# Another order of calls on TensorE: 32-bit work and 16-bit work in longer stretches

## Chip, cores and metric

The kernel runs on one Trainium2 chip, on all 8 cores at once, one sequence of the batch on each. Nothing is exchanged between cores. The metric is the time of the slowest core in device microseconds; lower is better. The profile shows one execution, on its slowest core.

## The reference

One layer with adaptive layer norm: a gated delta-rule attention, then a mixture of experts, each behind a modulated layer norm and a gate. The change touches the attention alone. Cut to what matters of it (16 key heads of 128, two value heads to each, 256 tokens a sequence):

```python
h = layernorm(x) * (1 + ca) + sa
qkv, z = h @ W_qkv.T, h @ W_z.T
beta = sigmoid(h @ W_b.T)
decay = exp(-softplus(h @ W_a.T + dt_bias) * exp(A_log))
q, k, v = split(causal_conv(qkv, conv_w, taps=4))
k = k / max(norm(k), 1e-12)
def step(state, t):                       # one token after the other
    delta = (v_t - k_t @ state) * b_t
    state = state * d_t + outer(k_t, delta)
    return state, q_t @ state
y = (rmsnorm(o) * norm_w * silu(z)) @ W_out.T
x = x + ga * y
```

The experts follow: a router, 16 routed experts and a shared one.

## The kernel before

The attention of a core runs over 8 **units** of two key heads (four value heads); the 256 tokens are two **chunks** of 128. Instead of stepping through tokens, each unit solves a triangular system for each chunk: it builds a 128x128 matrix from the products of keys and the decays, inverts it approximately by doubling block sizes (levels 2, 4, 8, 16, 32, 64) in 16-bit, and refines the solution twice with 32-bit residuals.

On TensorE the work is written as a list of calls. Each call waits for its inputs and for its PSUM bank, and then issues a few matmuls:

- 32-bit calls: `project` (lines 401 to 406: six matmuls of 128x256, the weights split in a high and a low part, `Wh` and `Wl`; each step k, q, v0, v1, z0, z1 has two of these calls, b = 0 and 1, and only b = 0 waits), `turn` (420) and `turn_outputs` (531), transposes of four 128x128 blocks; `gram` (444), `residual` and `outputs` (both by the helper at 451), `state` (509), `read_state` (517) and `project_outputs` (542). The trace shows a 32-bit matmul of these last six as two instructions, so that two matmuls in the code are x4 there.
- 16-bit calls: `start_inverse` (451), `level` (465), `update` (475 and 478), `solve` (496), `spread_decay` (432), all with f16 or bf16 operands, and `keep_busy` (361), which multiplies zeros and is filler: its results are never read.

VectorE runs the convolutions (three passes, `convolve`, line 1509), the masks of a level (`level`, 1578), the scan of the decays (`scan`, 1530), the residuals (1585), gating (1621) and the gates at the end. ScalarE splits the weights' high parts (971, 1074) and copies banks out. GpSimd makes the low parts (1374), adds identities (1382) and normalises outputs. SyncE issues the loads. Every engine works through its own list in order; only semaphores tie the lists together.

The lists are written out by hand for the first units and the last, with a loop for the regular **turns** between them: on TensorE `for i in range(4, 8)`, four turns of 67 calls, in each of which projections of unit i-1 and i, levels of i-2 and i-1, solutions of i-3 and i-2 and output projections of i-4 and i-3 are interleaved. The list alone sets the order; there is no scheduler. Eight PSUM banks are shared by name (`BANK_ORDER`): a call that fills a bank waits until the step before it in that bank has been read. With the attention's end all engines meet, and the experts' part begins with an order of its own.

Of the kernel before, what the change touches and what calls it, by code (L numbers as in the profile page):

```python
# [111 lines left out]
def attention_phase(nc, k, ins):  # L112
# [6 lines left out]
    with ExitStack() as ctx:  # L119
# [46 lines left out]
        S = sb("S", [P, 2, 2 * DV])  # L166
# [190 lines left out]
        def _(pe):  # L357
# [224 lines left out]
            keep_busy(3, "k", 0)  # L582
# [20 lines left out]
            keep_busy(1, "Xt1", 0)  # L603
# [3 lines left out]
            project(0, "z1", 1)  # L607
            start_inverse(0, 1)
            start_inverse(0, 0)
            project(0, "v1", 0)  # L610
            project(0, "v1", 1)
            level(0, 2, 1)
            level(0, 2, 0)
            turn(0, "V0t")
            update(0, 2, 1)
            update(0, 2, 0)
            project(1, "k", 0)
            project(1, "k", 1)
            level(0, 4, 0)
            level(0, 4, 1)  # L620
            keep_busy(1, "Y0_0", 0)
            turn(0, "V1t")
            update(0, 4, 1)
            update(0, 4, 0)
            spread_decay(1, 0)
            keep_busy(1, "Y0_0", 0)
            level(0, 8, 0)
            keep_busy(2, "Y0_0", 0)
# [4 lines left out]
            level(0, 8, 1)  # L633
            turn(1, "Kt")
            keep_busy(1, "Y0_0", 0)
            update(0, 8, 1)
            update(0, 16, 0)
            keep_busy(2, "Y0_0", 0)
            level(0, 16, 1)
            keep_busy(2, "Y0_0", 0)  # L640
# [4 lines left out]
            project(1, "z0", 1)  # L645
            level(0, 32, 1)
            turn(1, "Kback")
            spread_decay(1, 1)
            update(0, 32, 0)
            gram(1, 0)  # L650
            update(0, 32, 1)
            gram(1, 1)
            level(0, 64, 1)
            level(0, 64, 0)
# [5 lines left out]
            project(1, "z1", 1)  # L660
            solve(0, 0, 0)
            start_inverse(1, 1)
            start_inverse(1, 0)
            project(1, "v1", 0)
            level(1, 2, 1)
            project(1, "v1", 1)
            level(1, 2, 0)
            residual(0, 1, 0)
            turn(1, "V0t")
            update(1, 2, 0)  # L670
            solve(0, 1, 0)
            update(1, 2, 1)
            project(2, "k", 0)
            residual(0, 2, 0)
            level(1, 4, 0)
            turn(1, "V1t")
# [3 lines left out]
            spread_decay(2, 0)  # L680
            update(1, 4, 0)
            update(1, 4, 1)
            state(0)
            level(1, 8, 1)
            project(2, "q", 0)
            level(1, 8, 0)
# [4 lines left out]
            read_state(0, "QS")  # L691
            level(1, 16, 0)
            turn(2, "Kt")
            solve(0, 0, 1)
            update(1, 16, 0)
            level(1, 16, 1)
            residual(0, 1, 1)
            level(1, 32, 0)
            project(2, "z0", 0)
            update(1, 16, 1)  # L700
            project(2, "z0", 1)
            outputs(0, 0)
            level(1, 32, 1)
            turn(2, "Kback")
            spread_decay(2, 1)
            update(1, 32, 0)
            solve(0, 1, 1)
            update(1, 32, 1)
            gram(2, 0)
            gram(2, 1)  # L710
            level(1, 64, 0)
            residual(0, 2, 1)
            project(2, "v0", 0)
            project(2, "v0", 1)
            solve(0, 2, 1)
            update(1, 64, 0)
            level(1, 64, 1)
            project(2, "z1", 0)
            project(2, "z1", 1)
            start_inverse(2, 0)  # L720
            update(1, 64, 1)
            outputs(0, 1)
            level(2, 2, 0)
            start_inverse(2, 1)
            solve(1, 0, 0)
# [3 lines left out]
            turn(2, "V0t")  # L729
            update(2, 2, 0)  # L730
            turn_outputs(0, 0)
            level(2, 2, 1)
            solve(1, 1, 0)
            project(3, "k", 0)
            update(2, 2, 1)
            project(3, "k", 1)
            level(2, 4, 0)
            level(2, 4, 1)
# [14 lines left out]
            for i in range(4, 8):  # L753
                project(i - 1, "q", 1)
                update(i - 2, 8, 1)
                read_state(i - 3, "KS")
                project_outputs(i - 4, 0, 1)
                level(i - 2, 16, 0)
                level(i - 2, 16, 1)
                read_state(i - 3, "QS")  # L760
                turn(i - 1, "Kt")
                solve(i - 3, 0, 1)
                update(i - 2, 16, 1)
                project_outputs(i - 4, 1, 0)
# [9 lines left out]
                solve(i - 3, 1, 1)  # L774
                update(i - 2, 32, 0)
                update(i - 2, 32, 1)
                gram(i - 1, 0)
                residual(i - 3, 2, 1)
                level(i - 2, 64, 1)
                gram(i - 1, 1)  # L780
                project(i - 1, "v0", 0)
                project(i - 1, "v0", 1)
                level(i - 2, 64, 0)
                solve(i - 3, 2, 1)
                update(i - 2, 64, 1)
                project(i - 1, "z1", 0)
                update(i - 2, 64, 0)
                project(i - 1, "z1", 1)
                solve(i - 2, 0, 0)
                outputs(i - 3, 1)  # L790
                start_inverse(i - 1, 0)
                start_inverse(i - 1, 1)
                project(i - 1, "v1", 0)
                residual(i - 2, 1, 0)
                level(i - 1, 2, 1)
                level(i - 1, 2, 0)
                project(i - 1, "v1", 1)
                turn(i - 1, "V0t")
                project_outputs(i - 4, 1, 1)
                update(i - 1, 2, 1)  # L800
                solve(i - 2, 1, 0)
                project(i, "k", 0)
                update(i - 1, 2, 0)
                residual(i - 2, 2, 0)
                turn_outputs(i - 3, 0)
                level(i - 1, 4, 0)
                level(i - 1, 4, 1)
                turn(i - 1, "V1t")
                solve(i - 2, 2, 0)
                project(i, "k", 1)  # L810
                turn_outputs(i - 3, 1)
                spread_decay(i, 0)
                update(i - 1, 4, 0)
# [6 lines left out]
                update(i - 1, 8, 0)  # L820

            read_state(5, "KS")
            project(7, "q", 1)
            level(6, 16, 0)
            project_outputs(4, 0, 1)
            update(6, 8, 1)
            read_state(5, "QS")
            solve(5, 0, 1)
            turn(7, "Kt")
            update(6, 16, 0)  # L830
            level(6, 16, 1)
            residual(5, 1, 1)
            project(7, "z0", 0)
            project(7, "z0", 1)
            update(6, 16, 1)
            solve(5, 1, 1)
            level(6, 32, 0)
            turn(7, "Kback")
            spread_decay(7, 1)
            outputs(5, 0)  # L840
            update(6, 32, 0)
            level(6, 32, 1)
            gram(7, 0)
            update(6, 32, 1)
            gram(7, 1)
            residual(5, 2, 1)
            level(6, 64, 1)
            project(7, "v0", 0)
            level(6, 64, 0)
            project(7, "v0", 1)  # L850
            update(6, 64, 0)
            solve(5, 2, 1)
            project(7, "z1", 0)
            update(6, 64, 1)
            outputs(5, 1)
            solve(6, 0, 0)
            start_inverse(7, 0)
            project(7, "z1", 1)
            start_inverse(7, 1)
            residual(6, 1, 0)  # L860
            project(7, "v1", 0)
            level(7, 2, 0)
            level(7, 2, 1)
            solve(6, 1, 0)
            project(7, "v1", 1)
            update(7, 2, 0)
            residual(6, 2, 0)
            turn_outputs(5, 0)
            update(7, 2, 1)
# [8 lines left out]
            keep_busy(1, "V0t", 7)  # L878
            state(6)
            level(7, 8, 0)  # L880
            turn(7, "V0t")
            level(7, 8, 1)
            read_state(6, "KS")
            update(7, 8, 0)
            update(7, 8, 1)
            read_state(6, "QS")
            turn(7, "V1t")
            level(7, 16, 1)
            level(7, 16, 0)
            solve(6, 0, 1)  # L890
            update(7, 16, 1)
            keep_busy(1, "res1_1", 6)
            residual(6, 1, 1)
            level(7, 32, 1)
            update(7, 16, 0)
            outputs(6, 0)
            solve(6, 1, 1)
            level(7, 32, 0)
            update(7, 32, 1)
            keep_busy(1, "res2_1", 6)  # L900
            update(7, 32, 0)
            residual(6, 2, 1)
            level(7, 64, 1)
            modulate(0, 0)
            modulate(0, 1)
            level(7, 64, 0)
            solve(6, 2, 1)
            update(7, 64, 1)
            update(7, 64, 0)
# [8 lines left out]
            residual(7, 2, 0)  # L918
            project_outputs(5, 1, 0)
            solve(7, 2, 0)  # L920
            project_outputs(5, 1, 1)
            state(7)
            modulate(1, 0)
            keep_busy(2, "KS", 7)
            read_state(7, "KS")
            spread_gates(0, 0)
            turn_outputs(6, 1)
            modulate(1, 1)
            spread_gates(0, 1)
            modulate(2, 0)  # L930
            modulate(2, 1)
            solve(7, 0, 1)
            read_state(7, "QS")
            residual(7, 1, 1)
# [1612 lines left out]
```

How the kernel before makes its waits and increments, by code:

```python
    def root(self, pool, k, var_done, rstd_done):  # L88
        pool.wait_ge(var_done, 1)
        pool.tensor_tensor(self.rstd[:], self.rstd[:], k.half[:, 0:CHUNKS], k.ALU.pow).then_inc(rstd_done, 1)
# [1 line left out]
    def standardise(self, dve, k, stats_done, moments_done, var_done, rstd_done, xn_done):  # L92
        ALU = k.ALU
        for j in range(CHUNKS):
            dve.wait_ge(stats_done, j + 1)
            dve.bn_aggr(self.moments[:, j, :], self.stats[:, j, :]).then_inc(moments_done, 1)
        dve.wait_ge(moments_done, CHUNKS)
        dve.tensor_scalar(self.rstd[:], self.moments[:, :, 1], LN_EPS, None, ALU.add).then_inc(var_done, 1)
        dve.wait_ge(rstd_done, 1)
        for j in range(CHUNKS):
            last = dve.tensor_scalar(self.xn[:, j, :], k.x[:, j, :], self.moments[:, j, 0:1], self.rstd[:, j:j + 1],
                                     ALU.subtract, ALU.mult)
        last.then_inc(xn_done, 1)
# [146 lines left out]
        def wait_filled(eng, step, n):  # L250
            eng.wait_ge(filled[STEP[step][0]], count(step, n) + 1)
# [1 line left out]
        def wait_emptied(eng, step, n):  # L254
            eng.wait_ge(emptied[STEP[step][0]], count(step, n) + 1)
# [1 line left out]
        def wait_free(eng, step, n):  # L258
            if count(step, n):
                eng.wait_ge(emptied[STEP[step][0]], count(step, n))
# [34 lines left out]
        @block.sync  # L296
# [50 lines left out]
                if n >= 4:  # L347
                    for c in range(CHUNKS):
                        sp.wait_ge(projected[c], n - 3)
                    load_wo(n - 2)
```

## Time and profile before

| what | us |
|---|---|
| median of three runs | 381.45 |
| the three runs | 381.07 to 381.47 |
| the profiled execution | 381.1 |
| its span on the slowest core (core 2) | 379.3 |
| spans of the eight cores | 377.8 to 379.3 |
| TensorE busy in it | 357.5 (94%) |
| VectorE / ScalarE / GpSimd busy | 290.1 / 262.5 / 210.7 |

The attention fills the span up to about 306 us, the experts the rest. A busy share is an average over stages: the start, in which one unit's chain of steps is waited for, the regular turns, the end, where the last unit has no other beside it, and the experts. The time of an instruction includes the pipeline's depth, so instructions of TensorE overlap; the distance from start to start tells what one costs.

### The profile page before, as it was taken

How to read it: one execution, taken by the hardware profiler on the slowest of the kernel's cores; microseconds unless marked ns; L12 is line 12 of the kernel's file. 1: busy time of each engine (PE TensorE's matmuls, PEld its weight loads, DVE VectorE, ACT ScalarE, POOL GpSimd, SP SyncE).
4: the chain of work that ended last, by engine and by line, in shares of the span. 5: the costliest groups of instructions: out<-in, count | busy, mean ns of one | idle time of the engine just before them, and what ended most of it. 6: DMA issues, size and time to landing. Idle time of an engine off the chain costs nothing. (4 is left out here: it accounts for less than half of the span.)

```text
span 379.3 us, 9271 instructions; the slowest of 8 cores (377.8 to 379.3 us)
## 1 busy us (share of the span) xinstructions
PE 357.5 (94%) x3424; PEld 314.8 (83%) x3424; DVE 290.1 (76%) x619; ACT 262.5 (69%) x702; POOL 210.7 (56%) x188
## 2 busy tenths in 40 slices
PE   6977899999999999999999999999999889999995
PEld 4555768889899989999999999998778747999894
DVE  3589978989888997897898889787333667667765
ACT  3663776897888779868877887885835144576563
POOL 0248835549636917935862895390120355799753
PEclk9799999999999999999999999999999999999999
DMA  7970320500310340070052018104610059700000
GB/s 192 307 243 3 88 84 0 167 4 4 113 58 2 83 142 3 2 225 2 0 153 75 2 53 230 33 2 136 200 39 18 0 132 286 250 1 2 0 3 28
DMA packets 9548, 31.90 MB, mean 84 GB/s; under 512 B 2016, under 2 KB 2752, under 8 KB 8352
## 3 DMA queue, kind: packets, MB, share of 16 engines
q1 hardware_dynamic: 9216, 30.79, 27.3%
q8 instruction: 28, 0.46, 0.5%
q10 hardware_dynamic: 288, 0.52, 0.4%
q14 instruction: 16, 0.13, 0.1%
HBM read 31.05 MB, written 0.26 MB: 83 GB/s over the span
## 5 line engine op out<-in xcount | busy, mean ns | idle before, releaser
L1374 POOL TENSOR_TENSOR Wl<-W,Wh 128x512 fp32r<-128x512 f32 x48 | 61.6, 1288 | 63.9 <-ACT Wh L971 50.1
L401 PE MATMUL ps<-hh,Wh 128*128 128x256 f32 x192 | 56.9, 318 | 3.2 <-DVE PT L1559 0.9
L1026 ACT ACTIVATE XZ<-ps 128x512 f16<-128x512 f32 x80 | 45.1, 601 | 12.4 <-PE ps L478 12.1
L402 PE MATMUL ps<-hh,Wl 128*128 128x256 f32 x192 | 50.0, 282 | 0.0
L1382 POOL TENSOR_TENSOR U<-Araw,ident 128x512 f16<-128x512 f32 (+1 forms) x32 | 41.3, 1299 | 14.6 <-DVE Araw L1551 13.8
L1509 DVE SCALAR_TENSOR_TENSOR rawv<-ps,W,rawv 128x255 f32<-128x255 f32 (+2 forms) x96 | 41.7, 475 | 4.7 <-ACT rawv L977 4.0
L1578 DVE TENSOR_TENSOR N<-ps,mlev 128x256 f16<-128x256 f32 x96 | 37.8, 417 | 6.9 <-PE ps L465 6.5
L401 PEld LDWEIGHTS ps<-hh,Wh 128*128 128x128 f32 x192 | 36.6, 190 | 6.8 <-issue 5.0
L406 PE MATMUL ps<-hl,Wh 128*128 128x256 f32 x192 | 38.4, 281 | 0.0
L402 PEld LDWEIGHTS ps<-hh,Wl 128*128 128x128 f32 x192 | 36.8, 192 | 0.1
L1396 POOL TENSOR_TENSOR oscale<-omean,half 128x4 f32<-128x4 f32 x16 | 17.1, 1069 | 35.4 <-ACT omean L1066 35.4
L971 ACT ACTIVATE Wh<-W 128x512 fp32r<-128x512 f32 x45 | 28.7, 637 | 9.9 <-PE ps L406 9.9
L451 PE MATMUL ps<-Y,U 128*128 128x128 f32 x256 | 35.2, 280 | 0.3 <-issue 0.2
L1034 ACT ACTIVATE Y<-ps 128x512 f32<-128x512 f32 x48 | 28.7, 598 | 8.5 <-PE ps L496 6.3
L542 PE MATMUL ps<-WO,gated 128*128 128x256 f32 x128 | 33.6, 389 | 0.8 <-DVE gated L1621 0.8
L451 PEld LDWEIGHTS ps<-Y,U 128*128 128x128 f32 x256 | 31.5, 191 | 1.5 <-issue 1.1
L406 PEld LDWEIGHTS ps<-hl,Wh 128*128 128x128 f32 x192 | 29.7, 190 | 0.0
L2131 PE MATMUL ps_ffn<-hh,Fh 128*128 128x256 f32 x96 | 26.0, 292 | 0.6 <-ACT hh L2244 0.6
L478 PE MATMUL ps<-XZ,N 128*128 128x64 f16 x384 | 26.2, 193 | 0.0
L542 PEld LDWEIGHTS ps<-WO,gated 128*128 128x128 f32 x128 | 22.3, 190 | 3.5 <-DVE gated L1621 1.5
L2132 PE MATMUL ps_ffn<-hh,Fl 128*128 128x256 f32 x96 | 25.0, 282 | 0.0
L1530 DVE TENSOR_TENSOR_SCAN E<-ps,diagb 128x512 f32<-128x512 f32 x16 | 19.5, 1221 | 6.6 <-PE ps L432 6.5
(218 smaller groups left out, 1016.3 us busy)
## 6 DMA issues: line engine op xcount, KB each, us to landing
W<-in_wh SPq DMA_DIRECT2D x7, 1552.0 KB, 8.2
F_rest<-in_fw SPq DMA_DIRECT2D x16, 384.0 KB, 11.7
WO<-in_wo SPq DMA_DIRECT2D x8, 512.0 KB, 3.8
W<-in_fw SPq DMA_DIRECT2D x8, 384.0 KB, 6.6
N<-in_ident SPq DMA_DIRECT2D x6, 256.0 KB, 10.1
W<-in_wh SPq DMA_DIRECT2D x1, 1280.0 KB, 9.3
late<-in_wmod_rest SPq DMA_DIRECT2D x1, 1024.0 KB, 8.4
esel<-in_esel SPq DMA_DIRECT2D x1, 528.0 KB, 9.3
```

What stands on the lines that cost most here:

```text
L401: pe.matmul(out, Wh[s][:, b, h, :], k.hh[:, h, :], start=(h == 0), stop=False)
L402: pe.matmul(out, Wl[s][:, b, h, :], k.hh[:, h, :], start=False, stop=False)
L406: last = pe.matmul(out, Wh[s][:, b, h, :], k.hl[:, h, :], start=False, stop=(h == KH - 1))
L451: last = pe.matmul(bank(step)[:, q * P:(q + 1) * P], left(q), right(q), start=True, stop=True)
L542: last = pe.matmul(yacc[:, c, :], gated[:, c, q * P:(q + 1) * P], of(WO, n)[:, b, v, :], start=False, stop=True, skip_group_check=True)
L971: act.activation(Wh[s][:], projection_weights(n, step), ACT.Copy).then_inc(high_done[s], 1)
L1026: ins = act.activation(both, bank(step).rearrange("p (w j b) -> p w j b", w=2, b=b), ACT.Copy)
L1034: empties(act.activation(Y[:, 4 * c:4 * c + 4, :].rearrange("p q n -> p (q n)"), bank(step), ACT.Copy), step)
L1374: pool.tensor_tensor(Wl[s][:], projection_weights(n, step), Wh[s][:].bitcast(fp32), ALU.subtract) \
L1382: pool.tensor_tensor(out[:, 4 * c:4 * c + 4, :], Araw[:, c].rearrange("p b v t -> p (b v) t"), k.ident[:].unsqueeze(1).broadcast_to([P, 4, ...
L1509: last = dve.scalar_tensor_tensor(out[:, b, back:T], src[:, b, 0:T - back], tap(n, step, back, b), out[:, b, back:T], ALU.mult, ALU.add)
L1578: empties(dve.tensor_tensor(half(N[b][:], b, g, 0), columns(bank(step)[:, 0:256], b), mask, ALU.mult), step)
```

## The change

The calls stay the same, with the same operands, on every engine. What changes is their order in the start, in the regular turns and in the end, on TensorE, VectorE, ScalarE and GpSimd, and the number of fillers. On TensorE calls of the same width now stand next to each other more often. In a turn there are 21 stretches of 32-bit calls before and 13 after; ahead of the loop 48 and 43; from the last turn to the end of the attention 37 and 29. Fillers ahead of the loop go from 49 to 62, behind it from 21 to 16. The experts' part is not touched. The core of the diff on TensorE:

```diff
-            keep_busy(3, "k", 0)
+            keep_busy(5, "k", 0)
             project_decays()
             project(0, "k", 0)
             project(0, "k", 1)
-            keep_busy(9, "q", 0)
+            keep_busy(13, "q", 0)
             project(0, "q", 0)
             project(0, "q", 1)
-            keep_busy(4, "res1_0", 0)
-            turn(0, "Kt")
             turn_decays()
             keep_busy(6, "res1_0", 0)
+            turn(0, "Kt")
+            keep_busy(7, "res1_0", 0)
...
             for i in range(4, 8):
+                update(i - 2, 8, 1)
                 project(i - 1, "q", 1)
-                update(i - 2, 8, 1)
                 read_state(i - 3, "KS")
-                project_outputs(i - 4, 0, 1)
+                read_state(i - 3, "QS")
                 level(i - 2, 16, 0)
                 level(i - 2, 16, 1)
-                read_state(i - 3, "QS")
                 turn(i - 1, "Kt")
+                project_outputs(i - 4, 0, 1)
+                update(i - 2, 16, 1)
                 solve(i - 3, 0, 1)
-                update(i - 2, 16, 1)
+                update(i - 2, 16, 0)
                 project_outputs(i - 4, 1, 0)
-                update(i - 2, 16, 0)
                 residual(i - 3, 1, 1)
+                level(i - 2, 32, 0)
+                level(i - 2, 32, 1)
                 project(i - 1, "z0", 0)
-                level(i - 2, 32, 1)
                 project(i - 1, "z0", 1)
-                level(i - 2, 32, 0)
...
-                level(i - 1, 8, 0)
                 state(i - 2)
                 level(i - 1, 8, 1)
+                level(i - 1, 8, 0)
                 project(i, "q", 0)
                 update(i - 1, 8, 0)
...
             project_outputs(7, 1, 0)
             project_outputs(7, 1, 1)
-            keep_busy(12)
+            keep_busy(7)
```

The built programs show it on TensorE near the head of a regular turn, from the reading of the state (L517) on. Two matmuls of the code in L517 and L542 are four instructions in the trace. Before:

```order
L517 MATMUL ps<-S,KQ 128x256 x2
L542 MATMUL ps<-WO,gated 128x256 x2
L465 MATMUL ps<-XZ,U_1 128x64 x8
L517 MATMUL ps<-S,KQ 128x256 x2
L420 MATMUL ps<-ident,rawk 128x128 x4
L496 MATMUL ps<-RB,XZ 128x128 x4
L475 MATMUL ps<-N,XZ 128x64 x4
L478 MATMUL ps<-XZ,N 128x64 x4
L542 MATMUL ps<-WO,gated 128x256 x2
```

and after:

```order
L517 MATMUL ps<-S,KQ 128x256 x4
L465 MATMUL ps<-XZ,U_1 128x64 x8
L420 MATMUL ps<-ident,rawk 128x128 x4
L542 MATMUL ps<-WO,gated 128x256 x2
L475 MATMUL ps<-N,XZ 128x64 x4
L478 MATMUL ps<-XZ,N 128x64 x4
L496 MATMUL ps<-RB,XZ 128x128 x4
L475 MATMUL ps<-N,XZ 128x64 x4
L478 MATMUL ps<-XZ,N 128x64 x4
L542 MATMUL ps<-WO,gated 128x256 x2
```

The second reading of the state now follows the first with nothing between, and the output projection (L542) has moved behind the transpose (L420).

On VectorE, at the seam of two turns (L1621 gates outputs, L1530 is the scan, L1578 a level, L1509 a pass of the convolution of k), before:

```order
L1621 SCALAR_TENSOR_TENSOR gated<-ps,nw,silz 128x512
L1530 SCALAR_TENSOR_TENSOR E<-ps,diagb 128x512
L1578 TENSOR_TENSOR N<-ps,mlev 128x32x8
L1509 SCALAR_TENSOR_TENSOR rawk<-ps,W,rawk 128x255 x2
L1578 TENSOR_TENSOR N<-ps,mlev 128x32x8
```

and after, where the new program's line numbers are larger by one:

```order
L1622 SCALAR_TENSOR_TENSOR gated<-ps,nw,silz 128x512
L1531 SCALAR_TENSOR_TENSOR E<-ps,diagb 128x512
L1510 SCALAR_TENSOR_TENSOR rawk<-ps,W,rawk 128x255 x2
L1579 TENSOR_TENSOR N<-ps,mlev 128x32x8 x2
L1510 SCALAR_TENSOR_TENSOR rawk<-ps,W,rawk 128x254 x2
```

The first pass of the convolution now stands ahead of the two level steps, which follow each other.

On TensorE near the start of the program (L371 and L380 are the first modulation and the transposes of x, L388 the projection of the decays), the difference:

```order
 L371 MATMUL ps<-scT,On 128x1 x8
 L380 MATMUL ps<-ident,DQS 128x128 x4
-L361 MATMUL ps<-zeros 128x512 x3
+L361 MATMUL ps<-zeros 128x512 x5
 L388 MATMUL ps<-hT,wab 64x256 x2
 L401 MATMUL ps<-hh,Wh 128x256
```

Two more fillers stand ahead of the projection of the decays.

## Rows read from the trace of the kernel before

**Rows 1.** The page's first line.

```profile
span 379.3 us, 9271 instructions; the slowest of 8 cores (377.8 to 379.3 us)
```

**Rows 2.** Windows: stretch; busy PE, PEld, DVE, ACT, POOL; PEclk; DMA.

```profile
10.00:20.00 10.00, 9.17 (x43) 5.48 (x41) 5.78 (x11) 5.33 (x12) 2.52 (x2) 0.78 0.98 299
...
100.00:120.00 20.00, 20.00 (x215) 18.47 (x213) 17.17 (x38) 16.04 (x45) 8.66 (x9) 1.00 0.26 81
...
240.00:260.00 20.00, 20.00 (x233) 18.82 (x232) 17.23 (x34) 14.65 (x44) 11.48 (x10) 1.00 0.01 2
260.00:280.00 20.00, 19.11 (x211) 15.97 (x208) 10.03 (x23) 15.07 (x44) 2.05 (x2) 1.00 0.54 159
```

**Rows 3.** Timeline of TensorE's matmuls, 151 to 154 us: start, length, instruction.

```profile
151.52 0.28 PE L401 MATMUL ps<-hh,Wh 128*128 128x256 f32 x1
151.64 0.28 PE L402 MATMUL ps<-hh,Wl 128*128 128x256 f32 x1
...
153.51 0.29 PE L478 MATMUL ps<-XZ,N 128*128 128x64 f16 x4
153.63 0.36 PE L401 MATMUL ps<-hh,Wh 128*128 128x256 f32 x1
153.83 0.28 PE L402 MATMUL ps<-hh,Wl 128*128 128x256 f32 x1
```

**Rows 4.** Timeline of TensorE's weight loads, the same stretch.

```profile
151.40 0.19 PEld L401 LDWEIGHTS ps<-hh,Wh 128*128 128x128 f32 x1
...
153.61 0.19 PEld L401 LDWEIGHTS ps<-hh,Wh 128*128 128x128 f32 x1
```

**Rows 5.** Timeline of TensorE, reading the state and output projection.

```profile
169.98 1.11 PE L517 MATMUL ps<-S,KQ 128*128 128x256 f32 x4
170.93 1.03 PE L542 MATMUL ps<-WO,gated 128*128 128x256 f32 x4
171.79 0.40 PE L465 MATMUL ps<-XZ,U 128*128 128x64 f16 x8
```

**Rows 6.** Timeline of TensorE, outputs and residual.

```profile
154.67 1.11 PE L451 MATMUL ps<-Y,PT 128*128 128x128 f32 x8
155.61 0.61 PE L451 MATMUL ps<-ident,XZ 128*128 128x128 f16 x8
...
156.83 1.05 PE L451 MATMUL ps<-Y,U 128*128 128x128 f32 x8
157.72 0.40 PE L465 MATMUL ps<-XZ,U 128*128 128x64 f16 x8
```

**Rows 7.** Timeline of TensorE, second q projections of two units.

```profile
168.94 0.36 PE L401 MATMUL ps<-hh,Wh 128*128 128x256 f32 x1
...
201.17 0.36 PE L401 MATMUL ps<-hh,Wh 128*128 128x256 f32 x1
```

**Rows 8.** Timeline of VectorE, and of TensorE's update, at the seam of turns.

```profile
167.08 0.40 DVE L1578 TENSOR_TENSOR N<-ps,mlev 128x256 f16<-128x256 f32 x1
167.39 0.86 DVE L1509 SCALAR_TENSOR_TENSOR rawk<-ps,W,rawk 128x255 f32<-128x255 f32 x2
168.17 0.41 DVE L1578 TENSOR_TENSOR N<-ps,mlev 128x256 f16<-128x256 f32 x1
...
168.70 0.29 PE L475 MATMUL ps<-N,XZ 128*128 128x64 f16 x4
```

**Rows 9.** Timeline of TensorE at the start; in brackets idle time and releaser.

```profile
10.37 1.49 PE L361 MATMUL ps<-zeros 128*128 128x512 f16 x3
11.78 1.97 PE L388 MATMUL ps<-hT,wab 128*64 128x256 f32 x4
...
15.56 2.12 PE L361 MATMUL ps<-zeros 128*128 128x512 f16 x9
...
18.50 0.39 PE L401 MATMUL ps<-hh,Wh 128*128 128x256 f32 x1 [0.83 <-POOL Wl L1374]
```

**Rows 10.** Timeline of TensorE at the attention's end.

```profile
301.66 1.99 PE L542 MATMUL ps<-WO,gated 128*128 128x256 f32 x8 [0.83 <-DVE gated L1621]
```

More of the change, by code:

```diff
@@ L632, in _ @@
             level(0, 16, 0)
-            level(0, 8, 1)
+            update(0, 8, 1)
             turn(1, "Kt")
+            update(0, 16, 0)
             keep_busy(1, "Y0_0", 0)
-            update(0, 8, 1)
-            update(0, 16, 0)
-            keep_busy(2, "Y0_0", 0)
             level(0, 16, 1)
-            keep_busy(2, "Y0_0", 0)
+            keep_busy(4, "Y0_0", 0)
             update(0, 16, 1)
@@ L645, in _ @@
             project(1, "z0", 1)
+            turn(1, "Kback")
             level(0, 32, 1)
-            turn(1, "Kback")
+            update(0, 32, 0)
             spread_decay(1, 1)
-            update(0, 32, 0)
+            keep_busy(1, "Y0_0", 0)
             gram(1, 0)
             update(0, 32, 1)
+            level(0, 64, 0)
             gram(1, 1)
             level(0, 64, 1)
-            level(0, 64, 0)
             project(1, "v0", 0)
@@ L680, in _ @@
             spread_decay(2, 0)
+            update(1, 4, 1)
             update(1, 4, 0)
-            update(1, 4, 1)
             state(0)
+            level(1, 8, 0)
+            project(2, "q", 0)
             level(1, 8, 1)
-            project(2, "q", 0)
-            level(1, 8, 0)
             project(2, "q", 1)
@@ L691, in _ @@
             read_state(0, "QS")
+            level(1, 16, 1)
             level(1, 16, 0)
-            turn(2, "Kt")
             solve(0, 0, 1)
             update(1, 16, 0)
-            level(1, 16, 1)
+            turn(2, "Kt")
             residual(0, 1, 1)
@@ L710, in _ @@
             gram(2, 1)
+            residual(0, 2, 1)
             level(1, 64, 0)
-            residual(0, 2, 1)
             project(2, "v0", 0)
             project(2, "v0", 1)
+            level(1, 64, 1)
             solve(0, 2, 1)
             update(1, 64, 0)
-            level(1, 64, 1)
             project(2, "z1", 0)
             project(2, "z1", 1)
+            update(1, 64, 1)
             start_inverse(2, 0)
-            update(1, 64, 1)
             outputs(0, 1)
+            solve(1, 0, 0)
             level(2, 2, 0)
             start_inverse(2, 1)
-            solve(1, 0, 0)
             project(2, "v1", 0)
@@ L729, in _ @@
             turn(2, "V0t")
+            level(2, 2, 1)
+            turn_outputs(0, 0)
             update(2, 2, 0)
-            turn_outputs(0, 0)
-            level(2, 2, 1)
             solve(1, 1, 0)
+            update(2, 2, 1)
             project(3, "k", 0)
-            update(2, 2, 1)
             project(3, "k", 1)
+            level(2, 4, 1)
             level(2, 4, 0)
-            level(2, 4, 1)
             residual(1, 2, 0)
@@ L877, in _ @@
             update(7, 4, 0)
-            keep_busy(1, "V0t", 7)
+            turn(7, "V0t")
             state(6)
+            level(7, 8, 1)
             level(7, 8, 0)
-            turn(7, "V0t")
-            level(7, 8, 1)
+            keep_busy(2, "KS", 6)
             read_state(6, "KS")
@@ L885, in _ @@
             update(7, 8, 1)
+            turn(7, "V1t")
             read_state(6, "QS")
-            turn(7, "V1t")
+            level(7, 16, 0)
             level(7, 16, 1)
-            level(7, 16, 0)
             solve(6, 0, 1)
+            update(7, 16, 0)
             update(7, 16, 1)
-            keep_busy(1, "res1_1", 6)
             residual(6, 1, 1)
+            outputs(6, 0)
+            level(7, 32, 0)
+            solve(6, 1, 1)
             level(7, 32, 1)
[L895 to L898, printed above, removed]
+            update(7, 32, 0)
             update(7, 32, 1)
-            keep_busy(1, "res2_1", 6)
-            update(7, 32, 0)
             residual(6, 2, 1)
+            spread_gates(0, 0)
+            level(7, 64, 0)
             level(7, 64, 1)
-            modulate(0, 0)
-            modulate(0, 1)
-            level(7, 64, 0)
             solve(6, 2, 1)
+            update(7, 64, 0)
             update(7, 64, 1)
-            update(7, 64, 0)
             project_outputs(5, 0, 0)
@@ L1757, in _ @@
             scan(1, 0)
+            level(0, 8, 1)
             level(0, 8, 0)
```

410 lines of the change are left out of this document (207 added, 203 removed).

## Prediction

> **What bounds the kernel now.** I read the page's first line first: the slowest core's span is 379.3 us [rows 1]; the execution that it belongs to took 381.1 us, so 1.8 us lie around the span. The median of the three runs shown is 381.45 us, 0.35 above this execution. Next the table of windows [rows 2]: from 100 to 120 us TensorE is busy 20.00 of 20.00 us, with VectorE at 17.17, ScalarE at 16.04 and GpSimd at 8.66, and TensorE reads 20.00 in all eight windows up to 260 us. In the middle nothing is waited for: TensorE's own list sets the pace. At 10 to 20 us it is otherwise (9.17 of 10, a good part of it filler on zeros, clock share 0.78: the lower level, 1.2 GHz, for part of the stretch), and at 260 to 280 us TensorE stands at 19.11 of 20. So I cost three stages apart: start, four regular turns, end.
>
> Since TensorE never waits in the middle, a busy share says nothing there; what counts is the distance from one matmul's start to the next. Inside a projection it is 0.12 us (151.52 to 151.64); when the projection follows four f16 matmuls, its first one takes 0.20 us (153.63 to 153.83), 0.08 more [rows 3]. The weight loads show where that comes from: between two projections the load of Wh starts at 151.40, 0.12 us ahead of its matmul at 151.52; after the f16 matmuls it starts at 153.61, only 0.02 us ahead of its matmul at 153.63 [rows 3, 4]. The same is seen in other 32-bit work: read_state after f16 matmuls takes 0.95 us (169.98 to 170.93), and project_outputs straight behind it, with as many matmuls of the same shape, 0.86 us (170.93 to 171.79) [rows 5]. A lone `outputs` after 16-bit work takes 0.94 us (154.67 to 155.61), a lone `residual` of the same shape after a projection 0.89 (156.83 to 157.72), so there the price is 0.05 [rows 6]. Going back from 32 bits to 16 costs nothing beyond this. The price is therefore paid once for each stretch of 32-bit calls between 16-bit ones, whatever 32-bit calls are in it: 0.08 us as a rule, 0.05 at the cheap end.
>
> The Trainium skill (TensorE: Matmul & The Clock Gate, section "Step-by-step: what each phase is for") says that the weights of the next tile load while the matmul of this tile runs. By that rule a change of kind costs nothing and the regular turns would stay as long as they are; rows 3 and 4 agree with it between 32-bit matmuls and differ after f16 ones, and the measurement decides.
>
> **The regular turns.** The diff leaves a turn's 67 calls as they are and changes only their order. Counted in the list, a turn has 21 stretches of 32-bit calls before and 13 after, 8 fewer. At 0.08 that is 0.64 us a turn, at 0.05 it is 0.40. Most of the 32-bit calls are projections and the pairs of rows 5, one of the 21 is of the cheap kind, so I take 0.60. A turn lasts 32.23 us (projection of q from 168.94 to 201.17) [rows 7]; it would become 31.6. Four turns give 4 x 0.60 = 2.4 us (1.6 to 2.6).
>
> That holds only if TensorE still waits for nothing. VectorE is the next bound: 17.17 of 20 us are 27.7 us in a turn of 32.23, so it leaves 4.5 us, and the turn can shrink by 0.6. But the new order takes slack out of single waits. The tightest that I find is at the turn's end. Before, VectorE runs the scan, the level step (167.08) and then a convolution (167.39), and the `update` that uses the level's result starts at 168.70 [rows 8]: that result is there at 167.08 + 0.40 = 167.48, 1.2 us early. After the change the convolution stands ahead of the level step. Its two instructions hold VectorE for 0.78 us (167.39 to 168.17), so the result comes at about 167.48 + 0.78 = 168.26. On TensorE `update` comes some 0.3 us sooner than before, counted from the spread of the decays that lets the scan run, since the regrouping moves one `update` ahead of that spread and saves a stretch: about 168.4. I reckon it a draw, with at most 0.1 to 0.2 us of new wait in a turn; nobody else on VectorE is late for it, since the convolution that moved ahead feeds a transpose many calls later. The other moved steps of ScalarE and GpSimd (weight splits, copies of Y and XZ, rounded systems) keep the same work; I cost them at nothing, since ScalarE idles 4 us and GpSimd 11 us in 20 [rows 2]. Should one of them come late, TensorE waits there in each of the four turns, as in rival 1.
>
> **The start.** The first part has 13 more fillers (62 for 49). Filler before `project_decays` goes from 3 to 5. Before, three run from 10.37 to 11.78, 0.47 us each at the lower clock [rows 9]. Two more push `project_decays` by up to 0.9 us, and the q weights, q's convolutions and the chain of VectorE behind them with it. The same window shows the higher level coming on (mean share 0.78 [rows 2]), and what is pushed past that point runs in half the time; between 0 and 0.9 us I take 0.45. The 13 fillers ahead of q (9 before) lie in a wait: nine start at 15.56 and take 2.12 us, and q's projection comes at 18.50, held by the low part of its weights from GpSimd [rows 9]. Four more at 2.12/9 = 0.24 us are 0.94 us, and fit in the 0.83 us of idle time [rows 9] plus the slip of the weights. Other fillers stand ahead of waits for VectorE as before. Against this the start has 5 stretches fewer (0.4 us at most), and VectorE gets a level step of unit 0 ahead of the scaling of unit 1's keys, which waits for GpSimd. Net: 0.2 us lost, bounds 1.5 lost and 1.0 won.
>
> **The end.** From the last turn to the last state the list has 8 stretches fewer (32 to 24): 0.64 us if TensorE sets the pace there, none if the chain of the last unit does. TensorE is busy 19.11 of 20 us [rows 2], so mostly the former; I take 0.4. Behind the last state a chain through all engines ends at the projections at 301.66, which waited 0.83 us for VectorE's gating [rows 10]; the moved gate and modulation matmuls lie beside it, and the five fillers taken off the very end run while VectorE adds and takes statistics. I cost both at nothing.
>
> Sum: 2.4 - 0.2 + 0.4 = 2.6 us off a span of 379.3, so 376.7; the execution 378.5; against the median 381.45 - 2.6 = 378.85, call it **378.8**.
>
> **Rivals.**
> 1. *A new wait in every turn (slower).* The convolution pass ahead of the level step is not hidden at all, because VectorE reaches the scan late, and TensorE stands before `update` for 0.8 us a turn [rows 8]. It then loses 4 x (0.8 - 0.6) = 0.8 instead of winning 2.4; with the ends, 382.0. It decides from 0.6 us of waiting a turn on. For it: the draw above. Against: VectorE idles 2.8 us in 20 [rows 2]. Chance 0.09.
> 2. *Filler that is not hidden (same).* The 13 added fillers stand on the path: 13 x 0.24 = 3.1 us at the higher clock instead of the 0.45 that I allow, so the turns' gain is eaten: 381.45 - 2.4 - 0.4 + 3.1 = 381.75, or near 381 if half are hidden. For it: the idle time ahead of q (0.83) is shorter than the filler added there (0.94) [rows 9]. Against: the weights of q slip too, and the other fillers stand ahead of waits as well. Chance 0.09.
> 3. *The 0.08 us doesn't go with the stretch (same).* The late weight load is paid for something that the new order keeps, such as the waits at the head of a call. Turns stay at 32.23: 381.45 + 0.2 - 0.4 = 381.2. Against: the projection at 153.63 is a second half, which waits for nothing, and pays it [rows 3]. Chance 0.04. The rule of the Trainium skill quoted above (TensorE: Matmul & The Clock Gate, "Step-by-step: what each phase is for") would give the same time.
> 4. *Part of it.* New waits of 0.2 to 0.3 us a turn eat half: 380.0, still faster. It is in the forecast's own spread.
>
> **How the numbers follow.** The forecast, with part 4 in it, has 0.78; its own range is 377.2 (2.6 in the turns, 0.64 at the end, 1.0 won at the start) to 380.65 (1.6 in the turns, none at the end, 0.8 lost at the start). About 0.2%, 0.8 us, is what can be told from no change; faster means under 380.7. Rivals 2 and 3 fall within it, rival 1 lies above. The range goes up to 381.3 to take in rival 3 and half of rival 2. Faster 0.78, same 0.13, slower 0.09.
>
> **What would show it.** The profile after: a turn (one unit's second q projection to the next) of 31.5 to 31.7 us; projections behind 32-bit calls at 0.12 us from the first matmul on; TensorE at 20.00 of 20 between 100 and 255 us. Rival 1 would show as idle time of TensorE released by the level step on VectorE, rival 2 as the first regular turn beginning over 1 us later, rival 3 as turns of 32.2 us. Wrong would be the whole if the turns shrink and the end of the attention still comes when it did.

## The result, and the profile after

The changed kernel takes 378.87 us in the median of five runs (378.28 to 379.80) where the kernel before takes 381.35 beside it: a ratio of 0.9932, 95% interval 0.9921 to 0.9943, 2.5 us won. The forecast was 378.8. The profiled execution took 379.1 us. The head of its page, which answers to [rows 1]:

```profile
span 377.3 us, 9287 instructions; the slowest of 8 cores (374.8 to 377.3 us)
...
PE 356.3 (94%) x3432; PEld 313.4 (83%) x3432; DVE 288.6 (76%) x619; ACT 260.0 (69%) x702; POOL 210.7 (56%) x188
```

The windows of the changed kernel, which answer to [rows 2] (stretch; busy PE, PEld, DVE, ACT, POOL; PEclk; DMA):

```profile
100.00:120.00 20.00, 20.00 (x221) 18.54 (x220) 17.68 (x39) 16.34 (x47) 9.77 (x9) 1.00 0.23 81
...
200.00:220.00 20.00, 19.51 (x209) 18.27 (x206) 16.54 (x35) 16.13 (x47) 13.46 (x12) 1.00 0.06 22
220.00:240.00 20.00, 19.86 (x220) 18.56 (x219) 18.87 (x44) 16.70 (x48) 11.70 (x11) 1.00 0.53 149
240.00:260.00 20.00, 19.82 (x235) 18.53 (x233) 16.76 (x34) 14.33 (x42) 11.61 (x10) 1.00 0.03 4
260.00:280.00 20.00, 19.45 (x201) 15.65 (x200) 9.89 (x22) 14.02 (x44) 3.70 (x4) 1.00 0.54 157
```

TensorE is still busy without a gap from 100 to 200 us, but from 200 on it is not: a wait has come in that was not there before. The grouping itself is seen in TensorE's timeline, at the place of [rows 5]:

```profile
168.44 0.36 PE L401 MATMUL ps<-hh,Wh 128*128 128x256 f32 x1
...
169.24 1.89 PE L517 MATMUL ps<-S,KQ 128*128 128x256 f32 x8
170.97 0.40 PE L465 MATMUL ps<-XZ,U 128*128 128x64 f16 x8
...
200.05 0.36 PE L401 MATMUL ps<-hh,Wh 128*128 128x256 f32 x1
...
232.33 0.36 PE L401 MATMUL ps<-hh,Wh 128*128 128x256 f32 x1
```

Both readings of the state now follow a projection and take 170.97 - 169.24 = 1.73 us together, 0.865 each; in [rows 5] the one behind 16-bit work took 0.95. From one second q projection to the next it is 200.05 - 168.44 = 31.61 us where [rows 7] gave 32.23. The next distance, 232.33 - 200.05 = 32.28, is the odd one.

The profile holds all eight cores, and each of their turns agrees within 0.03 us. So the time can be laid out by stages: each number is the distance between the starts of two calls on TensorE, the median of eight cores (a turn from its first call in the list to the next turn's first call).

| stage | before | after | difference | forecast |
|---|---|---|---|---|
| up to the first q projection | 18.25 | 18.71 | +0.46 | +0.45 |
| from there to the first turn | 86.01 | 85.30 | -0.71 | -0.25 |
| turns 1 to 3 | 96.70 | 94.75 | -1.95 | -1.8 |
| turn 4 | 32.34 | 32.53 | +0.19 | -0.6 |
| last turn's end to last state | 48.30 | 47.60 | -0.70 | -0.4 |
| last state to the experts | 24.94 | 24.94 | 0 | 0 |
| experts | 72.46 | 72.44 | 0 | 0 |

The differences add up to -2.7 us; the median span of the cores fell from 379.0 to 376.3. The forecast's total is there, but not in the places where it was put: the fourth turn lost where it was to win 0.6, and the start and the end won 0.8 us more than was reckoned.

In most executions of the first eight experiments some cores showed a lower granted clock in the experts' part (77.7 us instead of 72.4), which widens the intervals of their ratios; their stage times below are medians over the cores at a granted clock of 0.985 or more.

### The profile page after: what moved, and what is told of

Read it like the earlier page. It is cut to its first block and busy times, and to the rows that moved or that the text cites. A ratio compares the mean times of both kernels' runs of the same rounds, so it can differ in the third digit from the quotient of the medians.

```text
span 377.3 us, 9287 instructions; the slowest of 8 cores (374.8 to 377.3 us)
## 1 busy us (share of the span) xinstructions
PE 356.3 (94%) x3432; PEld 313.4 (83%) x3432; DVE 288.6 (76%) x619; ACT 260.0 (69%) x702; POOL 210.7 (56%) x188
## 5 line engine op out<-in xcount | busy, mean ns | idle before, releaser
L401 PE MATMUL ps<-hh,Wh 128*128 128x256 f32 x192 | 54.8, 308 | 1.9 <-DVE KQ L1510 0.6
L451 PE MATMUL ps<-Y,U 128*128 128x128 f32 x256 | 34.4, 277 | 0.1
L542 PE MATMUL ps<-WO,gated 128*128 128x256 f32 x128 | 33.6, 388 | 0.0
L451 PEld LDWEIGHTS ps<-Y,U 128*128 128x128 f32 x256 | 31.9, 191 | 1.2 <-issue 0.6
L478 PE MATMUL ps<-XZ,N 128*128 128x64 f16 x384 | 25.1, 193 | 0.0
L361 PE MATMUL ps<-zeros 128*128 128x512 f16 x78 | 23.7, 423 | 1.0 <-DVE zeros L1711 1.0
```

The costliest lines, as they stand in the source:

```text
L401: pe.matmul(out, Wh[s][:, b, h, :], k.hh[:, h, :], start=(h == 0), stop=False)
L451: last = pe.matmul(bank(step)[:, q * P:(q + 1) * P], left(q), right(q), start=True, stop=True)
L542: last = pe.matmul(yacc[:, c, :], gated[:, c, q * P:(q + 1) * P], of(WO, n)[:, b, v, :], start=False, stop=True, skip_group_check=True)
```

## The wait in the fourth turn

Here is the same place in the third and in the fourth turn of the changed kernel: VectorE's two masks that start the inverse of a unit (`first_level`, L1569), GpSimd's list beside them, and TensorE's `start_inverse` (L451) that uses their result.

```profile
184.80 0.76 DVE L1569 TENSOR_TENSOR XZ<-U,m 128x512 f16<-128x512 f16 x2 [0.82 <-PE ps L496]
...
184.73 1.03 POOL L1397 TENSOR_TENSOR oscale<-omean,half 128x4 f32<-128x4 f32 x1
...
186.67 0.61 PE L451 MATMUL ps<-ident,XZ 128*128 128x128 f16 x8
...
214.83 0.75 DVE L1579 TENSOR_TENSOR N<-ps,mlev 128x256 f16<-128x256 f32 x2
216.39 2.70 DVE L1569 TENSOR_TENSOR XZ<-U,m 128x512 f16<-128x512 f16 x2 [0.81 <-PE ps L496]
...
213.81 3.80 POOL L1383 TENSOR_TENSOR U<-Araw,ident 128x512 f16<-128x512 f32 x3
217.56 2.43 POOL L1362 TENSOR_TENSOR diagb<-ident,tokw 128x512 f32<-128x512 f32 x2
...
218.26 0.39 PE L451 MATMUL ps<-ident,XZ 128*128 128x128 f16 x4
219.14 0.40 PE L451 MATMUL ps<-ident,XZ 128*128 128x128 f16 x4 [0.49 <-DVE XZ L1569]
```

The two masks took 0.76 us in turn 3 and 2.70 in turn 4. They have the same operands and begin at the same point (184.80 + 31.6 = 216.4). What differs is GpSimd: in turn 3 it computes a power of four elements a partition, in turn 4 it works through whole tiles, because behind its loop the changed list puts the systems of unit 6 and the decay diagonals of unit 7 ahead of the normalising. TensorE's second `start_inverse` then waits, and VectorE's convolution, which stands behind the masks, is late for the next transpose; together the turn is 0.93 us longer than its neighbours.

The same meeting is found in the kernel before, where it cost TensorE nothing. In its fourth turn the first mask runs beside a whole-tile operation of GpSimd and takes 1.05 us, the second one 0.41; in turns 1 to 3 of the changed kernel this hold-up is gone:

```profile
217.36 1.38 DVE L1568 TENSOR_TENSOR XZ<-U,m 128x512 f16<-128x512 f16 x2
...
216.84 1.29 POOL L1382 TENSOR_TENSOR U<-Araw,ident 128x512 f16<-128x512 f32 x1
218.09 1.20 POOL L1396 TENSOR_TENSOR oscale<-omean,half 128x4 f32<-128x4 f32 x1
...
220.07 0.61 PE L451 MATMUL ps<-ident,XZ 128*128 128x128 f16 x8
```

What the new order on TensorE took away is the room behind the masks: from their start to that of `start_inverse` it was 220.07 - 217.36 = 2.71 us, and it is 186.67 - 184.80 = 1.87 in turn 3 of the changed kernel. The second half of `start_inverse` follows 0.22 us later in both. Masks of 2.70 us no longer fit into that.

The Trainium skill (SBUF — State Buffer, section "Who interferes with whom") says that a VectorE instruction with two inputs in SBUF contends with a GpSimd instruction that reads SBUF, and that the pair of ports that the two share is an exclusive lock. The trace agrees: 2.70 us for two masks (taken singly, each ends 0.3 us after an instruction of GpSimd has ended), while the level masks beside the same GpSimd work, with one input in PSUM, keep their 0.38 us each (0.75 for two at 214.83). By that rule the small power, which reads SBUF as well, would contend with them too; the row at 184.80 shows no delay beside it, and the measurement decides.

## Experiments

Theory A: each stretch of 32-bit calls costs 0.08 us, in the turns and in the end alike; the fourth turn's wait comes from GpSimd's list; the start pays for two fillers and wins the rest by its order. The rivals (B to H) stand in the expectations. The start, the turns and the end hold the same calls in both kernels on every engine, so that they can be exchanged.

**e1, the start alone.** The calls ahead of the loops as after, loops and ends as before.

```diff
             turn_x()
-            keep_busy(3, "k", 0)
+            keep_busy(5, "k", 0)
             project_decays()
...
             project(0, "k", 1)
-            keep_busy(9, "q", 0)
+            keep_busy(13, "q", 0)
             project(0, "q", 0)
             project(0, "q", 1)
-            keep_busy(4, "res1_0", 0)
-            turn(0, "Kt")
...
```

> The new order ahead of the regular turns (on all four engines, with its fillers), the regular turns and the end as before. Theory A, from the traces of both kernels over all eight cores: the start as a whole wins 0.24 us (the decays' projection comes 1.0 us later, the fifth unit's turn begins 0.24 earlier), every turn stays at 32.23 us: 381.1 us. Theory B, the forecast's term: the two fillers ahead of the decays cost more than the five stretches give, 0.2 us lost: 381.55. Theory C: the gain of the whole change comes from the start's waits, not from the turns: well under 380.

Measured: ratio 1.0056 (1.0005 to 1.0108). The first turn begins at 103.99 us (104.26 before), turns 33.78, 32.24, 32.24, 32.34, end 48.30. The 0.27 between the two is no measure by itself, since the first turn of single cores begins anywhere from 102.5 to 104.5 us with the old start: the first weights arrive at different times. What does not depend on that is the way from the first q projection to the first turn: 85.32 us here, as in the changed kernel (85.30), and 86.01 with the old start. With the loss ahead of q (counted under e8) the start wins about 0.34 us, near what A said; B falls, and so does C, which put the whole gain there. The total missed: at the joint the first turn takes 1.55 us more, with 1.0 us of idle time of TensorE for VectorE's residual, a level and the keys. The loops of the engines do not begin at the same point of the work, and an old loop behind a new start does not fit; this is a price of the experiment and not of the change.

**e2, the turns alone.** Loops as after, start and end as before.

```diff
             for i in range(4, 8):
+                update(i - 2, 8, 1)
                 project(i - 1, "q", 1)
-                update(i - 2, 8, 1)
                 read_state(i - 3, "KS")
-                project_outputs(i - 4, 0, 1)
+                read_state(i - 3, "QS")
...
```

> Only the regular turns in the new order, on all four engines; start and end as before. Theory A: each of the four turns loses 8 stretches of 32-bit calls at 0.08 us, 31.6 us instead of 32.23, the fourth too, since GpSimd's list behind its own loop is the old one; 4 x 0.64 = 2.55, so 378.8 us. Theory D: the wait of the fourth turn (32.5 us in the changed kernel) belongs to the new order of the turns on TensorE and VectorE: three turns of 31.6 and one of 32.5, 379.5 us. Theory E: the price doesn't go with the stretch: turns of 32.2, 381.3.

Measured: ratio 0.9958 (0.9890 to 1.0027). Turns 32.99, 31.58, 31.61, 31.60, end 48.31. The first again pays for the joint, 1.4 us, so the total is not 378.8. The other three show the full gain, the fourth too: D and E fall. With GpSimd's old list behind its loop there is no wait in the fourth turn.

**e3, the end alone.** What stands behind the loops as after.

```diff
-            read_state(5, "KS")
             project(7, "q", 1)
-            level(6, 16, 0)
+            read_state(5, "KS")
             project_outputs(4, 0, 1)
             update(6, 8, 1)
+            level(6, 16, 0)
             read_state(5, "QS")
...
             project_outputs(7, 1, 1)
-            keep_busy(12)
+            keep_busy(7)
```

> Only what stands behind the loops in the new order, on all four engines, with its fillers. Theory A: from the end of the last turn to the last state 47.6 us instead of 48.3 (8 stretches at 0.08, all of it on the path), nothing after that; the fourth turn gets some of the wait that GpSimd's new list brings, 0 to 0.9 us: 380.65 to 381.55. Theory B, the forecast's term: 0.4 us won and nothing in the fourth turn: 380.95.

Measured: ratio 1.0007 (0.9943 to 1.0071), which settles nothing; turns 32.24, 32.24, 32.23, 32.23, end 47.60, tail 24.94. The end wins 0.70 us, as A said, and not 0.4. The fourth turn is 0.11 us shorter than in the kernel before, as long as the others; another call stands behind it now, so that its end is taken at another place. GpSimd's new list brings no wait of TensorE beside the old turns, although VectorE's masks are held up there almost as long as in the changed kernel, 2.49 us for the two:

```profile
216.63 2.49 DVE L1567 TENSOR_TENSOR XZ<-U,m 128x512 f16<-128x512 f16 x2
...
219.34 0.61 PE L451 MATMUL ps<-ident,XZ 128*128 128x128 f16 x8
```

The old order leaves 219.34 - 216.63 = 2.71 us, and they fit. So the wait needs both: GpSimd's new list, which holds up the masks, and TensorE's new order, which has less room behind them.

**e4, GpSimd's list put right.** The changed kernel with one edit:

```diff
-            systems(6, 1)
-            decay_starts(7)
-            split_low(7, "k")
             normalise_outputs(4, 0)
-            split_low(7, "q")
+            systems(6, 1)
+            split_low(7, "k")
             normalise_outputs(4, 1)
+            decay_starts(7)
+            split_low(7, "q")
```

> The changed kernel with six calls of GpSimd behind its loop put back into the order of the regular turns: the normalising of chunk 0 ahead of the systems of unit 6, the decay diagonals of unit 7 behind the normalising of chunk 1. Theory A: VectorE's two masks that start unit 6's inverse took 1.5 and 1.3 us in the changed kernel because GpSimd works through whole tiles beside them; beside GpSimd's small powers they take 0.42 each as in the three turns before, the fourth turn falls from 32.5 to 31.6 us and the kernel to 378.0 us. Theory D: the wait comes from the order on TensorE and VectorE: the fourth turn stays at 32.5, 378.9 us.

Measured: ratio 0.9959 (0.9892 to 1.0027); turns 31.55, 31.60, 31.61, 31.59, everything else as in the changed kernel. Timeline of VectorE, GpSimd and TensorE in the fourth turn:

```profile
215.30 0.76 DVE L1569 TENSOR_TENSOR XZ<-U,m 128x512 f16<-128x512 f16 x2 [0.81 <-PE ps L496]
...
215.23 1.02 POOL L1397 TENSOR_TENSOR oscale<-omean,half 128x4 f32<-128x4 f32 x1
...
217.17 0.61 PE L451 MATMUL ps<-ident,XZ 128*128 128x128 f16 x8
```

The masks take 0.76 us again, the eight matmuls of `start_inverse` run in one piece, and 0.93 us are won (32.53 to 31.59).

**e6, the wait made in the other turns.** The changed kernel, GpSimd's three regular turns in the order of the end of its list:

```diff
-                normalise_outputs(i - 5, 0)
                 systems(i - 3, 1)
+                decay_starts(i - 2)
                 split_low(i - 2, "k")
-                normalise_outputs(i - 5, 1)
-                decay_starts(i - 2)
+                normalise_outputs(i - 5, 0)
                 split_low(i - 2, "q")
+                normalise_outputs(i - 5, 1)
```

> The changed kernel with GpSimd's three regular turns put into the order that its list has behind the loop: systems and decay diagonals ahead of the normalising. TensorE, VectorE and ScalarE as in the changed kernel. Theory A, VectorE's masks are held up by whole-tile work on GpSimd beside them: the masks of units 3 to 5 go from 0.42 us each to 1.3 to 1.5, and turns one to three from 31.6 to 32.5 like the fourth: 2.8 us more, 381.7. Theory D, the fourth turn's wait has another origin: turns one to three stay at 31.6, 378.9.

Measured: ratio 1.0074 (1.0013 to 1.0134); turns 32.59, 32.53, 32.53, 32.52. Timeline of VectorE and GpSimd in the first turn:

```profile
120.53 2.76 DVE L1569 TENSOR_TENSOR XZ<-U,m 128x512 f16<-128x512 f16 x2 [0.85 <-PE ps L496]
...
120.52 1.31 POOL L1383 TENSOR_TENSOR U<-Araw,ident 128x512 f32<-128x512 f32 x1
121.78 2.43 POOL L1362 TENSOR_TENSOR diagb<-ident,tokw 128x512 f32<-128x512 f32 x2
```

With nothing moved on VectorE or TensorE, all turns get the 0.93 us. Taken away by e4 and made at will by e6, this cause is shown; e3 shows that it takes the new turns as well.

**e5, four stretches cut again.** The changed kernel, each turn on TensorE:

```diff
+                level(i - 2, 16, 0)
                 read_state(i - 3, "QS")
-                level(i - 2, 16, 0)
                 level(i - 2, 16, 1)
...
-                level(i - 2, 32, 1)
                 project(i - 1, "z0", 0)
+                level(i - 2, 32, 1)
                 project(i - 1, "z0", 1)
...
-                level(i - 2, 64, 0)
                 project(i - 1, "v0", 0)
+                level(i - 2, 64, 0)
                 project(i - 1, "v0", 1)
...
+                level(i - 1, 8, 1)
                 state(i - 2)
-                level(i - 1, 8, 1)
                 level(i - 1, 8, 0)
```

> The changed kernel with four stretches of each regular turn cut in two again, on TensorE alone: one 16-bit level call is put between two 32-bit calls (the two readings of the state, the two z0 projections, the two v0 projections, the output projection and the state). No call is added. Theory A, price per stretch: each turn gets 4 x 0.08 = 0.32 us longer, 31.6 to 31.92, the fourth 32.5 to 32.6 or 32.85; about 1.2 us in all, 380.1. Theory E, the price hangs on something else that the new order removed (waits at the heads of calls, the banks): turns stay at 31.6, 378.9. A cheap price of 0.05: 31.8, 379.7.

Measured: ratio 0.9979 (0.9907 to 1.0051); turns 31.97, 32.02, 32.02, 32.86, so 0.42 more in each of the first three turns and 0.33 in the fourth. TensorE at the first cut, first turn:

```profile
135.47 1.02 PE L517 MATMUL ps<-S,KQ 128*128 128x256 f32 x4
136.33 0.28 PE L465 MATMUL ps<-XZ,U 128*128 128x64 f16 x4
136.44 1.11 PE L517 MATMUL ps<-S,KQ 128*128 128x256 f32 x4
137.39 0.28 PE L465 MATMUL ps<-XZ,U 128*128 128x64 f16 x4
```

The first reading takes 136.33 - 135.47 = 0.86 us, the second, now behind a level, 137.39 - 136.44 = 0.95. Call by call, the second turn against that of the changed kernel, the cuts cost 0.08 (reading), 0.08 (z0), 0.10 (v0) and 0.16 us. In the last, 0.08 is the state's, and 0.08 lies ahead of the level that was moved up: its weights load at 132.19 us, 0.12 after ScalarE ends the copy that the level reads, so it is most likely a wait; that was not tried apart. E falls, and so does the cheap price of 0.05.

**e7, fewer fillers in the start.** e4 with

```diff
-            keep_busy(5, "k", 0)
+            keep_busy(3, "k", 0)
...
-            keep_busy(13, "q", 0)
+            keep_busy(9, "q", 0)
```

> The run with GpSimd's six calls put back (378.0 us was expected of it), and in the start the fillers ahead of the decays' projection back from 5 to 3 and those ahead of q from 13 to 9. Theory A: the two fillers ahead of the decays stand on the path (the chain is decays and k projected, then ScalarE's high and GpSimd's low part of q's weights, then q), those ahead of q are hidden: the decays' projection 0.6 to 0.9 us earlier, the regular turns begin 0.4 to 0.9 earlier: 377.3. Theory F, all that filler is hidden or the start is bound behind it: the turns begin when they did, 378.0. Theory G (rival 2 of the forecast), the fillers ahead of q stand on the path as well: 1.8 us earlier, 376.2.

**e8** has 1 in place of the 3.

```diff
-            keep_busy(3, "k", 0)
+            keep_busy(1, "k", 0)
```

> As the run before, with 1 filler ahead of the decays' projection in place of 3. Theory A: the modulated rows are ready some 0.3 us ahead of the decays' projection even with three fillers, so 0.3 us more is won: 377.0. Theory H: the filler keeps the clock; with less of it TensorE stays longer at the lower of its two levels, and the regular turns begin no sooner or later: 377.3 or more.

Measured: ratios 0.9896 (0.9789 to 1.0003) and 0.9976 (0.9928 to 1.0023). The time at which the first weights arrive varies from core to core, so the start is counted from the transposes of x (L380), the median over all cores of all runs with the same start:

| start | decays | first q projection | first turn |
|---|---|---|---|
| before, 3 and 9 (24 cores) | 2.30 | 8.85 | 94.87 |
| after, 5 and 13 (48 cores) | 3.16 | 9.22 | 94.53 |
| e7 and e9, 3 and 9 (16 cores) | 2.30 | 8.85 | 94.14 |
| e8, 1 and 9 (8 cores) | 2.34 | 9.93 | 95.20 |

Single cores of one start lie up to 2 us apart in the last two columns, so the medians carry the weight. From the first k projection to the first q projection it is 4.65 us (median over the same cores) with 13 fillers ahead of q and with 9, and from there to the first turn 85.3 both times: the four more are hidden, and G falls. The two ahead of the decays cost 0.86 us there and 0.37 at q: part of it comes back, since what follows runs at the higher speed sooner (from the decays' projection to that of k 13.39 to 15.09 us, 1.70, in the changed kernel's slowest core; 10.81 to 12.71, 1.90, in the core of e7 shown below). F falls too, 0.39 us are won. With one filler nothing more is won at the decays and 1.08 us are lost at q. TensorE in one core of e7 and of e8:

```profile
9.39 1.49 PE L361 MATMUL ps<-zeros 128*128 128x512 f16 x3
10.81 1.97 PE L388 MATMUL ps<-hT,wab 128*64 128x256 f32 x4
...
13.82 0.28 PE L401 MATMUL ps<-hh,Wh 128*128 128x256 f32 x1
13.94 0.28 PE L402 MATMUL ps<-hh,Wl 128*128 128x256 f32 x1
...
17.48 0.39 PE L401 MATMUL ps<-hh,Wh 128*128 128x256 f32 x1 [0.83 <-POOL Wl L1375]
```

```profile
10.17 0.63 PE L361 MATMUL ps<-zeros 128*128 128x512 f16 x1
11.56 1.94 PE L388 MATMUL ps<-hT,wab 128*64 128x256 f32 x4 [0.76 <-DVE hT L1646]
...
14.88 0.41 PE L401 MATMUL ps<-hh,Wh 128*128 128x256 f32 x1
15.09 0.41 PE L402 MATMUL ps<-hh,Wl 128*128 128x256 f32 x1
...
19.15 0.39 PE L401 MATMUL ps<-hh,Wh 128*128 128x256 f32 x1 [0.58 <-POOL Wl L1375]
```

In this core of e7 TensorE does not stand ahead of the decays, and in the second half of the k projection a matmul takes 0.12 us (13.82 to 13.94); with one filler it waits 0.76 us for VectorE, and the same matmuls take 0.21 (14.88 to 15.09). Over all cores the k projection lasts 2.73 us in e8 and 1.64 in e7 and e9 (medians), and that is the 1.08 lost at q. So the third and second filler are worth their time, as H said: with them TensorE reaches the higher speed sooner.

**e9 and e10, the best version and the changed kernel side by side.** e9 is e7's kernel; e10 is the changed kernel without an edit. e9 against it:

```diff
-            keep_busy(5, "k", 0)
+            keep_busy(3, "k", 0)
...
-            keep_busy(13, "q", 0)
+            keep_busy(9, "q", 0)
...
-            systems(6, 1)
-            decay_starts(7)
-            split_low(7, "k")
             normalise_outputs(4, 0)
-            split_low(7, "q")
+            systems(6, 1)
+            split_low(7, "k")
             normalise_outputs(4, 1)
+            decay_starts(7)
+            split_low(7, "q")
```

> The kernel of e7_fill_3_9 once more (the changed kernel, GpSimd's six calls behind its loop put back, 3 and 9 fillers in the start), timed against the kernel before. By the stages measured so far: 2.65 us of the change, 0.93 of the fourth turn and 0.5 of the start, so 4.1 us under before: 377.2 us, ratio 0.989. If the fourth turn's 0.93 or the start's 0.5 came back further on: 378 or more.

> The changed kernel itself beside the kernel of e9_best on one chip: 378.8 us, 1.4 us over it. If the difference between the two is under 0.5 us, the stages' gains don't reach the end.

Measured: e9 376.94 us, ratio 0.9888 (0.9873 to 0.9903); e10 378.15 us, ratio 0.9922 (0.9910 to 0.9935); 381.1 before beside them. The five times of e10 (377.85 to 378.30) and the four of e9 (376.56 to 377.31) don't overlap, and the difference of 1.2 us is about the 0.93 of the fourth turn and the 0.39 of the start. So the stages' gains do reach the end, and e9 is ahead of both kernels.

## Why the prediction held, and where it did not

- **The price of a stretch.** Held. Three turns won 0.69, 0.63 and 0.63 us where 0.60 was forecast, 8 x 0.08 = 0.64; e5 shows 0.08 to 0.10 for three of its cuts. The lone `outputs` that was to lower it to 0.60 did not. The rule quoted from the Trainium skill (TensorE: Matmul & The Clock Gate, "Step-by-step: what each phase is for"), by which a change of kind costs nothing, does not hold for this change of kind: e5 brings the price back with no call added. The fourth cut of e5 took 0.16 us, and half of that was not explained by a test.
- **The seam.** Held: the level's result was reckoned a draw, and `update` starts without idle time there; 0.0 of the 0.1 to 0.2 us allowed. It is as tight as it was reckoned: in the changed kernel the second mask of level 8 ends at 168.13 us and the `update` that uses it starts at 168.21.
- **"The other moved steps of ScalarE and GpSimd ... I cost them at nothing, since ScalarE idles 4 us and GpSimd 11 us in 20."** This step failed. A lot of idle time on GpSimd says that its work can be done elsewhere in the turn; it does not say that where it is done holds up nobody. GpSimd's whole tiles beside VectorE's masks cost 0.93 us in the fourth turn (e4, e6). The text had priced a late GpSimd step as a wait in all four turns, like rival 1; the wait came in one, by another way: the step was not late, it was in VectorE's way. And the search for places with little slack stopped at the turn's end; behind the masks the new order left 1.87 us of 2.71, and there the wait came in.
- **The start.** The term for the two fillers, 0.45, was right in size (0.46 in the pair of profiles, 0.37 over all cores), and the 13 fillers were hidden, as costed. The grouping's gain there was mis-sized: 0.71 us against the 0.25 that "0.2 lost, net" left for it. Five stretches at the price would be 0.4; where the rest comes from was not taken apart. The range was added up with 0.8 lost at the start as its upper bound, where the working had named 1.5.
- **The end.** Mis-sized: 0.4 taken, 0.70 measured (e3 gives the same 0.70 alone). The size fits 8 stretches counted in full (0.64), where "mostly" was taken; no run cut the stretches of the end again, so that this part is not shown by itself.
- **The total** came out to 0.1 us by luck: 0.8 us too much in the fourth turn stands against 0.15 in the other turns, 0.45 in the start and 0.3 in the end.
- **The rivals.** Rival 1 did not occur in its place. Rival 2: the two fillers ahead of the decays were not hidden, the four ahead of q were, and the other seven were not tried apart; the start as a whole won time. Rival 3 is refuted by e5.

## What to carry to other kernels

Where TensorE sets the pace, count the changes between 16-bit and 32-bit work in its list: each stretch of 32-bit calls cost 0.08 us here, and grouping is free as long as each result still comes early enough. When another engine's list is rearranged, look at what runs beside it as well as at when it is done: a VectorE operation on two SBUF tiles went from 0.38 to 1.35 us beside whole-tile work on GpSimd. Such a hold-up costs nothing as long as there is room behind it, and a tighter order can use up that room. At a seam between a loop and the code written out behind it, compare the two orders: here the one turn that differed was the one that lost.

## What was not expected of the hardware

The masks of 128x512 in f16 took 0.38 us beside a GpSimd power on four elements a partition (1.03 us long) and 1.3 to 1.5 beside GpSimd operations on 128x512: so it is not enough that GpSimd is busy. The two differ in the size of their tiles and in the operation, and which of these matters was not tried.

In the core of e8 shown above the matmuls of the k projection start 0.21 us apart, at little over half the speed of the later ones (0.12), while the windows report the higher level, 2.4 GHz, granted throughout (stretch; busy PE, PEld, DVE, ACT, POOL; PEclk; DMA):

```profile
12.00:14.00 2.00, 2.00 (x6) 1.03 (x5) 0.35 (x1) 0.46 (x1) 0.00 (x0) 1.00 1.00 320
14.00:16.00 2.00, 2.00 (x12) 2.00 (x10) 0.89 (x2) 1.21 (x4) 0.00 (x0) 1.00 1.03 332
```

So in this stretch the distance between matmuls says what TensorE's speed is, and the granted clock alone does not.
